# Norm scales moved from a GpSimd power to ScalarE's Ln and Exp, and a zero fill in 8 transfers of 4 KB pieces

### Which function is being tuned?

```python
x = x + wkv(time_decay, time_first, k=layernorm(x), v=ctx)      # 8 x 128 tokens, 256 channels, scan over tokens
h = rmsnorm(layernorm(x), norm_w)
topk_w, ids = top_k(softmax(h @ gate_w.T), 4)                   # 32 experts, weights renormalised
buf[e, pos] = h[token]                                          # dispatch, at most 256 rows for each expert
eo = (silu(buf @ w13_gate) * (buf @ w13_up)) @ w2               # expert by expert
x = x + sum_k(topk_w[k] * eo[slot of pick k]) + shared_expert(h)
# layernorm(x) = (x - mean) / sqrt(var + 1e-5); rmsnorm likewise, with 1e-6
```

### Which lines change?

The power on POOL goes, for both norms of the token stage; ACT computes Ln and then Exp with scale -0.5 in its place, with the first norm's epsilon as the bias of Ln. POOL's loop holds only the scatters. The source of the zero fill is now 32 partitions (every fourth) of a tile of 128x1056 zeros in the place of the weights of experts 0 to 2, whose load waits for the fill; each piece is four rows (4,224 bytes instead of 1,056), and a transfer covers eight experts.

```diff
-        zeros = xT[:, :, :, :].rearrange("p j h s -> p (j h s)")[:, 0:2 * RW]
+        zeros = w13_all[:, 0:3].rearrange("p e h a f -> p (e h a f)")[:, 0:ZROWS * RW]     # ZROWS = 4
...
-            zv = rows_in.rearrange("(m o n) c -> n m o c", o=2, n=ROWS_E)
+            zv = rows_in.rearrange("(m o n r) c -> n m o (r c)", o=2, r=ZROWS, n=ROWS_E // ZROWS)
+            zn = P // ZROWS
             for a in range(2):
-                for pair in range(0, E // 2, 2):
-                    for o, lo in ((0, a * P), (1, ROWS_E - (a + 1) * P)):
-                        sp.dma_start(zv[lo:lo + P, pair:pair + 2, o, :],
-                                     zeros.rearrange("p (e c) -> p e c", e=2)).then_inc(zeroed[a], 16)
+                for o, lo in ((0, a * zn), (1, (ROWS_E - (a + 1) * P) // ZROWS)):
+                    for m in range(0, E // 2, ZEXP):                                        # ZEXP = 8
+                        sp.dma_start(zv[lo:lo + zn, m:m + ZEXP, o, :],
+                                     zeros[0:P:ZROWS, :].unsqueeze(1).to_broadcast([zn, ZEXP, ZROWS * RW]))\
+                            .then_inc(zeroed[a], 16)
...
                 if i == REST_AT[1]:
+                    for a in range(2):
+                        sp.wait_ge(zeroed[a], 16 * E // ZEXP)
                     load_w13(W13L - 1)
...
-            def first_scales(n, lo, hi):      # on POOL
-                pool.wait_ge(s["mv1_done"], hi)
-                pool.tensor_scalar(ve1[:, lo:hi], mv1[:, lo:hi, 1], LN_EPS, 1.0, ALU.add, ALU.mult).then_inc(s["ve1_done"], 1)
-                pool.wait_ge(s["ve1_done"], n + 1)
-                pool.tensor_tensor(rstd1[:, lo:hi], ve1[:, lo:hi], neg_half[:, lo:hi], ALU.pow).then_inc(s["rstd1_done"], 1)
+            def first_scales(n, lo, hi):      # on ACT
+                act.wait_ge(s["mv1_done"], hi)
+                act.activation(ln_ve1[:, lo:hi], mv1[:, lo:hi, 1], ACT.Ln, bias=eps2[:, 0:1]).then_inc(s["ln_ve1_done"], 1)
+                act.wait_ge(s["ln_ve1_done"], n + 1)
+                act.activation(rstd1[:, lo:hi], ln_ve1[:, lo:hi], ACT.Exp, scale=-0.5).then_inc(s["rstd1_done"], 1)
...
-            def norm_scales(b):
-                pool.wait_ge(s["ve2_done"], b + 1)
-                if b >= 2:
-                    pool.wait_ge(s["base_ready"], b - 1)
-                pool.tensor_tensor(rs2[:, b % 2, :], ve2[:, b % 2, :], neg_half[:, 0:2], ALU.pow).then_inc(s["rs2_done"], 1)
...
-            for b in range(-2, B - 2):
-                if b >= 0:
-                    scatter(b, range(0, K // 2))
-                norm_scales(b + 2)
-                if b >= 0:
-                    scatter(b, range(K // 2, K))
+            for b in range(B - 2):
+                scatter(b, range(K))
...
             def shifts(b, j):                 # on ACT
                 ...
                 act.activation(nm2[:, j, :], mv2[:, j, 0:1], ACT.Copy, scale=-1.0).then_inc(s["nm2_done"], 1)
+                act.wait_ge(s["ve2_done"], b + 1)
+                act.activation(ln_ve2[:, j, :], ve2[:, j, :], ACT.Ln).then_inc(s["ln_ve2_done"], 1)
+                act.wait_ge(s["ln_ve2_done"], b + 1)
+                act.activation(rs2[:, j, :], ln_ve2[:, j, :], ACT.Exp, scale=-0.5).then_inc(s["rs2_done"], 1)
                 act.wait_ge(s["rs2_done"], b + 1)
```

More of the change, by code:

```diff
@@ L35 @@
 XB = 6
+ZROWS = 4
+ZEXP = 8
 BITS = 16
@@ L100, in xattn_moe @@
         sdn = sb("sdn", [P, C])
-        neg_half = sb("neg_half", [P, B])
         st1 = sb("st1", [P, B, 6])
         mv1 = sb("mv1", [P, B, 2])
-        ve1 = sb("ve1", [P, B])
+        ln_ve1 = sb("ln_ve1", [P, B])
         eps2 = sb("eps2", [P, 2])
@@ L122, in xattn_moe @@
         ve2 = sb("ve2", [P, 2, 2])
+        ln_ve2 = sb("ln_ve2", [P, 2, 2])
         rs2 = sb("rs2", [P, 2, 2])
@@ L176, in xattn_moe @@
         names = """colT_ready cols6_done x0_in x1_in v0_in v1_in col_in gw_in sh_in sdn_in zero_set consts ident_set tri_set
-            st1_done mv1_done low_done ve1_done rstd1_done nb1_done decay_e tf_clamped cols_done decay_done gwT_ready gwT_done
+            st1_done mv1_done low_done ln_ve1_done rstd1_done nb1_done decay_e tf_clamped cols_done decay_done gwT_ready gwT_done
             ek_ready ekv_ready xt_ready col0_done scan_done nd_done ln_ready r0_ready dr_done recip_done y_ready x1_ready st2_done
-            mv2_done ve2_done rs2_done nm2_done one_rs2_done nb2_done n_ready base_ready nt_ready hT_ready lg_ready
+            mv2_done ve2_done ln_ve2_done rs2_done nm2_done one_rs2_done nb2_done n_ready base_ready nt_ready hT_ready lg_ready
             top_ready idx_done expert_ready expo_done ew_ready esum_done rsum_done w_pick_done same_done same_w_done w_done diag_done onehot_done earlier_done
@@ L312, in _ @@
             pool.memset(tri[:, :], 1.0).then_inc(s["tri_set"], 1)
-            pool.memset(neg_half[:, :], -0.5).then_inc(s["consts"], 1)
             pool.memset(eps2[:, 0:1], LN_EPS).then_inc(s["consts"], 1)
@@ L332, in _ @@
                                pattern=[[1, P]], channel_multiplier=-1).then_inc(s["tri_set"], 1)
-            def first_scales(n, lo, hi):
-                pool.wait_ge(s["mv1_done"], hi)
-                pool.tensor_scalar(ve1[:, lo:hi], mv1[:, lo:hi, 1], LN_EPS, 1.0, ALU.add, ALU.mult).then_inc(s["ve1_done"], 1)
-                pool.wait_ge(s["ve1_done"], n + 1)
-                pool.tensor_tensor(rstd1[:, lo:hi], ve1[:, lo:hi], neg_half[:, lo:hi], ALU.pow).then_inc(s["rstd1_done"], 1)
-            pool.wait_ge(s["consts"], 9)
-            first_scales(0, 0, FIRST)
+            pool.wait_ge(s["consts"], 8)
             pool.memset(bit[:, :], 1.0).then_inc(s["bit_set"], 1)
@@ L346, in _ @@
                 pool.tensor_scalar(odd, odd, float(1 << (1 << i)), None, ALU.mult).then_inc(s["bit_set"], 1)
-            first_scales(1, FIRST, B)
-            def norm_scales(b):
-                pool.wait_ge(s["ve2_done"], b + 1)
-                if b >= 2:
-                    pool.wait_ge(s["base_ready"], b - 1)
-                pool.tensor_tensor(rs2[:, b % 2, :], ve2[:, b % 2, :], neg_half[:, 0:2], ALU.pow).then_inc(s["rs2_done"], 1)
             def scatter(b, ranks):
                 if b == 0:
-                    pool.wait_ge(zeroed[0], 16 * E // 2)
+                    pool.wait_ge(zeroed[0], 16 * E // ZEXP)
                 if b == 1:
-                    pool.wait_ge(zeroed[1], 16 * E // 2)
+                    pool.wait_ge(zeroed[1], 16 * E // ZEXP)
                 pool.wait_ge(s["n_ready"], b + 1)
@@ L438, in _ @@
             act.activation(nws[:, :], nw, ACT.Copy, scale=RMS_MEAN).then_inc(s["cols_done"], 1)
+            act.wait_ge(s["consts"], 8)
+            def first_scales(n, lo, hi):
[3 more added lines that the diff above has]
+                act.activation(rstd1[:, lo:hi], ln_ve1[:, lo:hi], ACT.Exp, scale=-0.5).then_inc(s["rstd1_done"], 1)
+            first_scales(0, 0, FIRST)
             act.wait_ge(s["tf_clamped"], 1)
@@ L448, in exp_k @@
             def exp_k(b, j):
+                if b == FIRST:
+                    first_scales(1, FIRST, B)
                 act.wait_ge(s["nb1_done"], 1 if b < FIRST else 2)
@@ L587, in _ @@
             dve.wait_ge(s["cols_done"], 5)
-            dve.wait_ge(s["consts"], 9)
+            dve.wait_ge(s["consts"], 8)
             def others_stats(b, j):
@@ L886, in _ @@
             pe.wait_ge(s["tri_set"], 2)
-            pe.wait_ge(s["consts"], 9)
+            pe.wait_ge(s["consts"], 8)
             def to_channels(b, j):
```

### What does the profiler show before the change?

How to read it: one execution, slowest core, us unless ns; L and a number is a source line. 1 busy time by engine, 2 the same in 40 slices (tenths; PEclk the granted TensorE clock), 3 DMA queues, 4 the chain that set the end, 5 groups by cost and what they waited for, 6 DMA issues and landing times.

```text
span 175.0 us, 2893 instructions
## 1 busy us (share of the span) xinstructions
PE 132.7 (76%) x740; PEld 114.2 (65%) x740; DVE 118.5 (68%) x421; ACT 86.7 (50%) x242; POOL 92.4 (53%) x117
## 2 busy tenths in 40 slices
PE   0243597962878555998689999999999999951991
PEld 0222385752777454776677998998999989841770
DVE  1397999997799962650499878878865787601660
ACT  2521675633674624313565688889864676000002
POOL 6504113718878877570026677777775577770000
PEclk9999999999999999999999999999999999996599
DMA  4999999999999999955863799996755521149986
GB/s 131 283 357 339 341 338 339 344 361 356 375 372 373 372 377 368 353 185 177 252 196 108 225 311 308 335 339 203 219 161 176 186 87 51 61 106 313 356 263 229
DMA packets 42081, 46.49 MB, mean 266 GB/s; under 512 B 3449, under 2 KB 40005, under 8 KB 42060
## 3 DMA queue, kind: packets, MB, share of 16 engines
q1 hardware_dynamic: 37584, 37.17, 67.0%
q0 software_dynamic: 3888, 8.53, 13.6%
q10 hardware_dynamic: 588, 0.53, 0.9%
HBM read 27.95 MB, written 20.48 MB: 277 GB/s over the span
## 4 chain that ended last, share of the span: by engine, by line
PE 43%; DVE 14%; issue 13%; POOL 13%; DMA 9%; ACT 5%; ACTq 0%; POOLq 0%; DVEq 0%
PE bank L992 18%; PE bank L1009 10%; POOL rows_in L363 8%; DMA w_all<-rows_out 6%; PE bank L978 5%; PE bank L955 5%; POOL rs L353 2%; DVE S L609 2%; PE bank L1056 2%; DVE st L569 2%; DMA x_all<-in_x_dram 2%; POOL rows_out L381 2%; DMA rows_out<-w_all,pick_idx 1%; POOL rstd L338 1%; PE bank L969 1%
## 5 line engine op out<-in xcount | busy, mean ns | idle before, releaser
L381 POOL DMA_INDIRECT rows_out<-w_all,pick_idx x49 | 48.0, 980 | 30.3 <-DVE w_all L832 13.3
L992 PE MATMUL bank<-xT,w_all 128*128 128x128 f32 (+2 forms) x256 | 41.0, 303 | 1.9 <-ACT xT L515 1.4
L363 POOL DMA_INDIRECT rows_in<-n_row,slot_all x32 | 31.9, 997 | 17.4 <-issue 7.9
L992 PEld LDWEIGHTS bank<-xT,w_all 128*128 128x128 f32 x256 | 35.6, 191 | 3.9 <-issue 3.5
L515 ACT ACTIVATE xT<-bank,nws 128x256 f32<-128x256 f32 x64 | 26.7, 472 | 11.2 <-PE bank L978 10.0
L1009 PE MATMUL bank<-w_all,act_t 128*128 128x256 f32 x92 | 25.4, 382 | 0.7 <-DVE act_t L826 0.7
L826 DVE TENSOR_TENSOR act_t<-sg,bank 128x256 f32<-128x256 f32 x32 | 13.4, 418 | 13.0 <-ACT sg L520 13.0
L1009 PEld LDWEIGHTS bank<-w_all,act_t 128*128 128x128 f32 x92 | 15.6, 190 | 2.1 <-issue 1.3
L520 ACT ACTIVATE sg<-bank 128x256 f32<-128x256 f32 x32 | 12.2, 381 | 8.7 <-PE bank L992 8.1
L978 PE MATMUL bank<-ident,xg 128*128 128x128 f32 x92 | 15.2, 273 | 0.7 <-issue 0.7
L978 PEld LDWEIGHTS bank<-ident,xg 128*128 128x128 f32 x92 | 11.9, 141 | 4.1 <-issue 1.3
(11 more groups left out here) (140 smaller groups left out, 243.6 us busy)
## 6 DMA issues: line engine op xcount, KB each, us to landing
w_all<-in_L_ffn_w_dram SPq DMA_DIRECT2D x12, 1024.0 KB, 14.3
rows_in<-xT SPq DMA_DIRECT2D x32, 264.0 KB, 7.8
xg<-rows_in SPq DMA_DIRECT2D x32, 264.0 KB, 3.4
w_all<-rows_out SPq DMA_DIRECT2D x3, 1024.0 KB, 9.2
w_all<-rows_out SPq DMA_DIRECT2D x4, 256.0 KB, 5.7
rows_out<-w_all,pick_idx POOLq DMA_INDIRECT x49, 4.5
x_all<-in_x_dram SPq DMA_DIRECT2D x1, 768.0 KB, 5.3
v_all<-in_ctx_dram SPq DMA_DIRECT2D x1, 768.0 KB, 7.5
```

Of the source, the lines that this page charges most:

```text
L363: pool.indirect_dma_start(rows_in, bass.IndirectOffsetOnAxis(ap=slot_all[:, b, k:k + 1], axis=0), n_row[:, b, :], None)\
L381: pool.indirect_dma_start(rows_out, bass.IndirectOffsetOnAxis(ap=pick_idx[:, e, a:a + 1], axis=0), yo[e][:, a, :], None, bounds_check=PICK ...
L992: last = nc.tensor.matmul(FG[j][:, a, lo:lo + slots], w13_all[:, expert(e), h, a, :], xT[:, j, h, lo:lo + slots], start=(h == 0), stop=(h ...
```

### How fast was the old version?

| | |
|---|---|
| median of three runs | 178.01 us |
| profiled execution | 176.91 us, of which the span is 175.0 us |
| busy: PE, DVE, POOL, ACT | 132.7, 118.5, 92.4, 86.7 us |
| last scan of a tile on DVE (L609) starts | 55.39 us |
| slots of the last tile (DVE L703) start | 70.97 us |
| shared expert's first matmuls (PE L955) start | 70.81 us |
| loads of expert rows (L254), first issue | 76.3 us |
| first transpose of expert rows (PE L978) | 80.45 us |
| first expert's matmuls (PE L992) | 82.67 us |
| zero memset 128x528 on POOL (L310) | 0.54 us |
| ACT on two columns (L479), on one (L477) | 0.28, 0.20 us |
| zero fill: 32 transfers of 264 KB | issued 3.4 to 28.7 us |
| DMA in 20 to 28 us, in 50 to 65 us | 338 GB/s, 373 GB/s |

### Faster or slower?

Run time went down by 2.9%.

| | before | after |
|---|---|---|
| median | 177.84 us (4 runs) | 172.71 us (4 runs) |
| ratio to before | | 0.9712, 95% interval 0.9647 to 0.9777 |
| profiled execution, its span | 176.91, 175.0 us | 172.53, 170.8 us |
| slots of the last tile start | 70.97 us | 65.79 us |
| first transpose of expert rows | 80.45 us | 75.77 us |

The slots of the last tile come 5.18 us earlier, the first expert's matmuls 4.66 us. The profiled span is 4.2 us shorter, the median 5.1 us.

The account below looks back on a forecast made before the run. Until about 71 us the token pipeline, within it the norm scale queued on POOL, was taken to set the end. Savings of 4.3, about 1.3 and 1.7 us, together about 7, gave 171.2 us, range 168.5 to 175.0.

Parts of the forecast that it names:

- terms of 4.3, 1.3 and 1.7 us: Token stage: DVE's idle time back 4.3 us, first norm on ACT 1.3, ACT's last-tile wait 1.7; together about 7.
- GpSimd's order set the token stage: Token stage: POOL works in program order, scatters before the power; ACT waited 10.1 us in six waits for it.
- the first norm's six columns: First norm: 1.52 us on POOL after 0.3 for the epsilon, about 0.5 on ACT, saving about 1.3 us.
- ScalarE's wait of 2.28 us for the power in the last tile: Last tile of the token stage: this wait shrinks to about 0.6 us, saving 1.7.
- DVE's idle time of 2.6 + 1.7 us comes back, 4.3: Token stage: the idle time of DVE, its busiest engine, in two stretches is all regained, 4.3 us.
- Larger pieces should end the fill a few microseconds earlier, which alone moves nothing once the power has left POOL: Zero fill: ends a few microseconds earlier, with no gain of its own after the power leaves POOL's queue.
- then run as before, since PE paces them: Shared expert and experts: begin about 7 us earlier, then run unchanged because PE paces them.
- a slower fill from 32 source partitions: Zero fill: second half ends near 45 us, scatters until 73, time near 179 us; chance of within 1% 0.06.

### Why was the prediction right, and where it was wrong?

The forecast was 171.2 us, faster by about 7, from terms of 4.3, 1.3 and 1.7 us; the kernel took 172.71, faster by 5.1, inside the range of 168.5 to 175.0.

**The main cause.** The full gain of 5.1 us needs both halves of the change. Taking the norm scales off GpSimd makes the token stage end 5.2 us earlier; the new zero fill ends sooner, and with it the weight loads queued behind it, early enough that the first expert rows arrive in time to use that. With the scales on ScalarE and the old fill the kernel took 177.48 us, ratio 1.0007: the last slots started at 65.59 us (70.97 before, 65.79 with the whole change), but TensorE then waited 3.56 us in one profile and 4.07 in another for the first rows, until 78.6 us. So the experts began at 80.83 us in the one, 2.8 later than with the whole change, and at 82.53 in the other, where a lower clock behind the wait cost 1.7 more. With the new fill alone the time was 175.86 us, ratio 0.9885, and the last slots came only 1.9 us earlier; with both the ratio was 0.9712. Two runs show that the late rows come from the weight loads: holding 2 MB of them back, with the old fill still there, gave 0.9803, and putting 2 MB more ahead of the rows, with the new fill, gave 1.0027.

**Right: GpSimd's order set the token stage.** The forecast said that ScalarE waited for a power that stood behind scatters. After the change that wait, 10.1 us in six waits, is gone, and VectorE paces the tiles 6.41 us apart. With the scales moved and the old fill kept, the last slots came as early as with the whole change.

**Right in size: the first norm and the last tile.** The forecast gave 1.3 us to the first norm's six columns; putting that norm back on GpSimd moved the last slots by 1.34 us. (The 0.3 us for the epsilon in that sum stands in none of the rows named with it; the trace has 0.29.) It gave 1.7 us to ScalarE's wait of 2.28 us for the power in the last tile; between the last tile's statistics and its top experts the gap shrank from 6.72 us (62.20 to 68.92) to 5.13 (58.60 to 63.73), 1.6 us.

**Mis-sized: VectorE's idle time.** The term "DVE's idle time of 2.6 + 1.7 us comes back, 4.3" counted all of it. Only one stall in it hung on the power, 2.05 us before a product whose input ScalarE made late, because its power had stood behind the wait for the fill. In the kernel before:

```profile
44.71 0.42 DVE L603 TENSOR_TENSOR ekv<-ek,v_all 128x256 f32<-128x256 f32 x1 [2.05 <-ACT ek L452]
```

The rest was a 0.60 us wait for TensorE before the last tile's statistics, which is still 0.60, and short gaps between instructions, of which 0.62 us are left in 38 to 50 us. With 2.1 in place of 4.3 the sum is 5.1 us; the last slots moved by 5.18.

**Wrong: the fill.** The step "Larger pieces should end the fill a few microseconds earlier, which alone moves nothing once the power has left POOL" looked only at who waits for the fill itself. After the power left, GpSimd's scatters alone did, and with the old fill their wait of 6.5 us made the last tile's first scatter only 0.5 us later; but ten weight loads of 1 MB stand behind the fill in the same queue, and the expert rows behind those. By an estimate from the measured rates, the fill of 8.65 MB (32 times 264 KB) takes 25.4 us at 340 GB/s and 20.7 at 417, so the loads behind it should end about 4.7 us earlier, nearly what the token stage gained. The traces agree: that queue (packets, MB, share of 16 engines) falls below a fifth in 74 to 75 us before the change, the first line, and in 69 to 70 us after it, the second.

```profile
q1 hardware_dynamic: 52, 0.05, 15.0%
q1 hardware_dynamic: 66, 0.07, 18.8%
```

So before the change the queue was all but empty just ahead of the first row load at 76.33 us. With the scales on ScalarE and the old fill the row load came at 73.33 us into a queue still 80% busy with weights (71 to 72 us), and took 5.01 us to land, behind a scatter that took 6.08. The forecast came near the measured time in part by luck: the change happened to hold what this step left out.

**Right only with the whole change: "then run as before, since PE paces them".** In the changed kernel TensorE waits for no rows and its granted clock stays at 1.00 until 150 us. The experts begin 4.66 us earlier, not the full 5.18: the shared expert's first sixteen matmuls took 5.58 us instead of 5.15, and between 4.97 and 6.37 in the other profiles, which no run here explains. Where the rows came late the step failed: TensorE idled 4.07 us with the old fill in one run and 5.59 us with 2 MB more ahead of the rows. The granted clock was then 0.50, the lower of its two levels (1.2 GHz), and the eight matmuls that followed took 3.49 and 3.62 us instead of 1.89.

The rival that was feared, a slower fill from 32 source partitions, did not come: the fill moved 417 GB/s where it had moved 340.

What stays open: with the old fill and 2 MB of weight loads held back, the experts began 0.6 us sooner than in the changed kernel, and the profiled run still ended 1.0 us later. Of these 1.6 us, 1.16 are one wait of TensorE for expert rows at 104.76 us; what makes up the rest is not shown. With the old fill and the scales on ScalarE, the four longest of ten runs (178.31 us and more) had a mean granted clock of 0.961, the fastest, which is the one profiled (175.08 us), 0.977; where the longest lost their time is not shown either.

### What carries over to other kernels?

When a stage is made to end earlier, follow the first data of the next stage back through its DMA queue: whatever was queued ahead of it (here a fill and the weight loads behind it) must move forward by as much, or be held back until the urgent loads are issued. An in-order engine that issues transfers should carry no small operation that another engine waits for. Of an engine's idle time, count only the stalls whose named releaser the change removes.

### What did the runs show of the hardware that was not expected?

Stores of zeros from SBUF to DRAM ran at 340 GB/s in pieces of 1,056 bytes and at 417 in pieces of 4,224, though the latter read only 32 of the 128 partitions. Transfers also grew from 264 to 1,056 KB; which of the two sizes made the difference was not tried.

Row loads of 264 KB, which landed in 3.4 us before the change and in 3.6 after it (medians of 32), took 5.01 and 6.90 us when weight loads were still under way. The Trainium skill, page "DMA: Bandwidth & Descriptors", section "Queues, rings and completion order", says that each DMA engine takes a queue's descriptors in the order of its ring, and takes turns between queues. This case agrees: the rows stand on the queue of the weight loads, and GpSimd's scatter, on another queue, was stretched too, to 6.08 us from the 5.0 us (66.71 to 71.72) in which it landed in the changed kernel.

Two profiles of the kernel with the old fill and the scales on ScalarE differ by 1.86 us although the rows came at the same time: TensorE idled 3.56 us in one and the granted clock stayed at 1.00; it idled 4.07 us in the other, and the clock was 0.50 in 80 to 82 us. The Trainium skill, page "TensorE: Matmul & The Clock Gate", section "Part 1: The HAM clock gate", says that the slow clock is the default and that activity releases it. This trace agrees: the clock was back at 1.00 in 84 to 88 us, after matmuls at 0.50.
